# The heads stage takes its rows in half groups of two tiles

**Profile.** One profiled execution on the slowest core, in us unless ns is written; L12 is line 12 of the kernel. 1 busy time (PEld: TensorE's weight loads), 2 busy tenths in 40 slices (PEclk: granted clock), 3 DMA queues, 4 the chain that ended last, 5 costly groups with the idle time before them and its releaser, 6 DMA issues.

```text
span 1056.8 us, 14563 instructions
## 1 busy us (share of the span) xinstructions
PE 815.1 (77%) x5027; PEld 551.5 (52%) x5027; DVE 655.7 (62%) x1850; ACT 372.7 (35%) x746; POOL 359.1 (34%) x490
## 2 busy tenths in 40 slices
PE   2727999356877788887989499788798998994374
PEld 1716888223444444443359466568343665773363
DVE  4683222347677777754977668996467338996321
ACT  2123444035555565661441534342200234441210
POOL 5324442565454442203854101102000004544254
PEclk9857999758989999998999599895899888996597
DMA  8506775100000000000000000000000050002220
GB/s 207 221 0 197 203 220 166 38 12 11 11 9 11 1 1 2 1 2 1 0 1 2 0 1 1 1 1 1 1 0 0 1 160 0 1 1 80 65 60 28
DMA packets 51770, 45.44 MB, mean 43 GB/s; under 512 B 6804, under 2 KB 47655, under 8 KB 51442
## 3 DMA queue, kind: packets, MB, share of 16 engines
q1 hardware_dynamic: 48146, 36.91, 11.9%
q0 software_dynamic: 3552, 7.61, 2.7%
HBM read 36.90 MB, written 7.80 MB: 42 GB/s over the span
## 4 chain that ended last, share of the span: by engine, by line
PE 56%; DVE 23%; issue 8%; POOL 6%; ACT 4%; DMA 3%; POOLq 0%; SPq 0%; DVEq 0%; ACTq 0%
PE psum L2388 6%; PE psum L1095 4%; PE psum L2013 3%; PE psum L1386 3%; PE psum L2603 3%; PE psum L2633 2%; DVE stats L149 2%; DVE XN L163 2%; PE psum L583 2%; PE psum L1363 2%; PE psum L1300 2%; PE psum L255 2%; DVE scratch L1627 2%; PE psum L1106 2%; DVE XN L1928 2%
## 5 line engine op out<-in xcount | busy, mean ns | idle before, releaser
L1627 DVE TENSOR_REDUCE scratch<-psum 128x2 f32<-128x512 f32 (+1 forms) x160 | 107.6, 686 | 62.5 <-PE psum L1343 40.9
L1545 ACT ACTIVATE scratch<-psum 128x512 f32<-128x512 f32 x160 | 94.0, 602 | 94.9 <-PE psum L1363 93.4
L219 POOL TENSOR_SCALAR veps<-moments 128x4 f32<-128x4 f32 x44 | 8.6, 195 | 306.9 <-DVE moments L152 303.0
L255 PE MATMUL psum<-ident,XN 128*128 128x128 f32 x144 | 31.3, 361 | 57.3 <-DVE XN L163 48.8
L876 DVE SCALAR_TENSOR_TENSOR scratch<-psum,b_block_bias,scratch 128x256 f32<-128x256 f32 (+1 forms) x48 | 18.6, 429 | 74.1 <-ACT scratch L1020 69.7
L943 POOL DMA_INDIRECT scratch<-pair_rows,b_gather_at x39 | 39.2, 1004 | 71.2 <-PE psum L1068 44.4
L2388 PE MATMUL psum<-late,scratch 128*128 128x512 f32 x128 | 58.4, 619 | 5.7 <-DVE routing_wide L2331 5.0
L2537 POOL TENSOR_TENSOR scratch<-scratch,arena 128x1024 f32<-128x1024 f32 x16 | 30.4, 1901 | 92.0 <-DVE arena L2757 92.0
L1343 PE MATMUL psum<-arena 128*128 128x512 bf16 x128 | 52.0, 414 | 5.1 <-ACT arena L1525 3.0
L1363 PE MATMUL psum<-scratch,arena 128*128 128x256 bf16 x256 | 50.6, 281 | 6.4 <-ACT scratch L1531 4.4
L255 PEld LDWEIGHTS psum<-ident,XN 128*128 128x128 f32 x144 | 22.0, 188 | 64.0 <-issue 31.1
(11 more groups left out here) (441 smaller groups left out, 2052.6 us busy)
## 6 DMA issues: line engine op xcount, KB each, us to landing
arena<-in_L_ffn_w SPq DMA_DIRECT2D x72, 128.0 KB
arena<-in_L_ffn_wg SPq DMA_DIRECT2D x24, 256.0 KB
wide<-in_L_xattn_Wkv SPq DMA_DIRECT2D x1, 2048.0 KB
wide<-in_L_ffn_W SPq DMA_DIRECT2D x1, 2048.0 KB, 8.7
late<-in_L_ffn_W SPq DMA_DIRECT2D x8, 256.0 KB, 6.3
pair_results<-scratch SPq DMA_DIRECT2D x15, 128.0 KB
X<-in_x SPq DMA_DIRECT2D x2, 512.0 KB, 5.0
C<-in_ctx SPq DMA_DIRECT2D x2, 512.0 KB, 6.6
```

The source lines that it names most:

```text
L255: last = t.transpose(c.bank[self.banks[g % 2]][:, i * P:(i + 1) * P], self.src[:, GROUP * g + i, :], c.ident[:])
L1545: a.activation(out, bank[3 + e % 2][:, :], ACT.Exp).then_inc(s["exp"], 1)
L1627: v.tensor_reduce(out, bank[m % 3][:, :].rearrange("p (h t) -> p h t", t=n), AX.X, ALU.max, negate=True).then_inc(s["maxed"], 1)
```

**Timings so far.**

| | before |
|---|---|
| time, median of 3 runs | 1058.12 us (1058.01 to 1060.27) |
| profiled execution, its own time | 1058.48 us |
| span of the profile | 1056.8 us |
| busy PE / DVE / ACT / POOL | 815.1 / 655.7 / 372.7 / 359.1 us |
| chain that ended last | PE 56%, DVE 23%, issue 8%, POOL 6%, ACT 4%, DMA 3% |

**Computes.**

```python
# second block, its end: two expert results per row, weighted, added to x
x = x + w1 * result[slot1] + w2 * result[slot2]
# third block, the "heads" stage, for each of 8 batches
xn = (x - mean(x)) / sqrt(var(x) + eps)
q, k, v = split(xn @ Wqkv)                   # 16 heads of 8
k, v = concat(k, context_k), concat(v, context_v)
p = softmax(q @ k.T * 8 ** -0.5)             # 256 x 320, per head
x = x + gate * (p @ v @ Wproj + b_proj)
```

**Change tried.** Statistics, inverse roots, normalising, transposing and copying can now go by halves of two tiles; the counts of the semaphores are doubled accordingly, and other stages still use whole groups. The heads stage uses halves throughout: half 0 is gathered, added, normalised and transposed first, half 1 follows while the first batch is prepared, and each of the loops 0 to 5 brings in half b + 2, where before the loops 0, 2 and 4 brought in a whole group each. GpSimd takes a half's inverse roots straight behind the key split, ahead of the loop's last two gathers, and adds the projection's bias by halves. The first batch's two copies of turned queries move from ScalarE to VectorE, and TensorE turns the first of them earlier. The core of the diff:

```diff
     def pool_group(self, g_, g):
+        self.invert(g_, GROUP * g, GROUP * g + GROUP)
+
+    def pool_half(self, g_, g, half):
+        self.invert(g_, GROUP * g + 2 * half, GROUP * g + 2 * half + 2)
+
+    def invert(self, g_, a, b):
+
         c = self.c
-        a, b = GROUP * g, GROUP * g + GROUP
-        g_.wait_ge(c.moments_done, GROUP * (self.group(g) + 1))
+        g = a // GROUP
+        within = b - GROUP * g
+        halves = 2 * self.group(g) + within // 2
+        g_.wait_ge(c.moments_done, GROUP * self.group(g) + within)
         g_.tensor_scalar(c.veps[:, a:b], c.moments[:, a:b, 1], self.mul, self.add,
-                         ALU.mult, ALU.add).then_inc(c.veps_done, 1)
-        g_.wait_ge(c.veps_done, self.group(g) + 1)
+                         ALU.mult, ALU.add).then_inc(c.veps_done, (b - a) // 2)
+        g_.wait_ge(c.veps_done, halves)
         g_.tensor_tensor(c.rstd[:, a:b], c.veps[:, a:b], c.minus_half[:, a:b],
-                         ALU.pow).then_inc(c.rstd_done, 1)
+                         ALU.pow).then_inc(c.rstd_done, (b - a) // 2)
...
+    def pe_halves(self, t, first, count):
+
+        c, g, n = self.c, first // 2, self.per_group
+        t.wait_ge(self.ready, self.base + (n * (first + count) // 2 if n > 1 else n * (g + 1)))
         if g >= 2:
             self.wait(t, g - 1)
-        for i in range(GROUP):
-            last = t.transpose(c.bank[self.banks[g % 2]][:, i * P:(i + 1) * P],
-                               self.src[:, GROUP * g + i, :], c.ident[:])
-        last.then_inc(c.transposed, 1)
+        for j in range(2 * first, 2 * (first + count)):
+            i = j % GROUP
+            last = t.transpose(c.bank[self.banks[g % 2]][:, i * P:(i + 1) * P], self.src[:, j, :], c.ident[:])
+        last.then_inc(c.transposed, count)
...
+    def act_halves(self, a, first, count):
+
+        c, g, half = self.c, first // 2, CHUNK // 2
+        a.wait_ge(c.transposed, 2 * self.before + first + count)
+        at = first % 2 * half
+        a.activation(self.dst[:, first * half:(first + count) * half],
+                     c.bank[self.banks[g % 2]][:, at:at + count * half],
+                     ACT.Copy).then_inc(c.turned_done, count)
...
         self.bias_sum.dve(v, c.X, s["added"])
-        for i in range(GROUP):
-            self.add_results(v, 0, i)
-        self.next.norm.stats(v, 0, self.all_in(v, 0))
-
-    def add_results(self, v, g, i):
+        for half in range(2):
+            if half:
+                self.next.norm.normalize(v, 0, 0)
+            self.add_results(v, half)
+
+    def landed(self, eng, half):
+
+        eng.wait_ge(self.c.gathered[half % NG], self.c.gathered_before[half % NG] - 64 * (1 - half // NG))
+
+    def add_results(self, v, half):
 
         c, s, own, r = self.c, self.s, self.own, self.c.routing
-        j = GROUP * g + i
-        if i == 0:
-            v.wait_ge(c.gathered[g], c.gathered_before[g])
-            v.wait_ge(s["added"], NG + GROUP * g)
-        own.link(v, v.scalar_tensor_tensor(c.X[:, j, :], self.results[g][:, 0, i, :], r.rows(4)[:, j:j + 1],
-                                           c.X[:, j, :], ALU.mult, ALU.add))
-        v.scalar_tensor_tensor(c.X[:, j, :], self.results[g][:, 1, i, :], r.rows(5)[:, j:j + 1], c.X[:, j, :],
-                               ALU.mult, ALU.add).then_inc(s["added"], 1)
-
-    def all_in(self, v, g):
-        v.wait_ge(self.s["added"], NG + GROUP * (g + 1))
+        g, tiles = half // 2, range(2 * half, 2 * half + 2)
+        self.landed(v, half)
+        v.wait_ge(s["added"], NG + 2 * half)
+        for j in tiles:
+            i = j % GROUP
+            own.link(v, v.scalar_tensor_tensor(c.X[:, j, :], self.results[g][:, 0, i, :], r.rows(4)[:, j:j + 1],
+                                               c.X[:, j, :], ALU.mult, ALU.add))
+            v.scalar_tensor_tensor(c.X[:, j, :], self.results[g][:, 1, i, :], r.rows(5)[:, j:j + 1], c.X[:, j, :],
+                                   ALU.mult, ALU.add).then_inc(s["added"], 1)
+        v.wait_ge(s["added"], NG + 2 * half + 2)
+        self.next.norm.tile_stats(v, tiles)
...
         self.next.context_keys(g, 0)
         for u in range(self.RING):
             g.wait_ge(self.written[u], 16 * self.uses(u))
-        self.gather_results(g, 0, 0, 2 * GROUP)
-        self.gather_results(g, 1, 0, GROUP)
-
-    def gather_results(self, g, q, first, count):
+        self.gather_results(g, 0, 0, 4)
+        self.gather_results(g, 1, 0, 2)
+        self.next.norm.pool_half(g, 0, 0)
+        self.gather_results(g, 1, 2, 2)
+        self.gather_results(g, 2, 0, 2)
...
-        def landed(q, count):
-            g.wait_ge(c.gathered[q], c.gathered_before[q] - 16 * (2 * GROUP - count))
-
-        def bias(q):
-            self.norm.wait_normed(g, GROUP * (q + 1))
-            rows = c.X[:, GROUP * q:GROUP * q + GROUP, :]
-            g.tensor_tensor(rows, rows, bc(self.b_proj[:, None, :], (P, GROUP, D)), ALU.add).then_inc(s["biased"], 1)
-
-        self.norm.pool_group(g, 0)
+        def bias(half):
+            self.norm.wait_normed(g, 2 * half + 2)
+            rows = c.X[:, 2 * half:2 * half + 2, :]
+            g.tensor_tensor(rows, rows, bc(self.b_proj[:, None, :], (P, 2, D)), ALU.add).then_inc(s["biased"], 1)
+
         self.load.wait(g)
         own.link(g, g.tensor_scalar(self.b_proj[:], self.b_proj[:], c.gates[:, 1:2], None, ALU.mult))
         keys(0)
-        gather(g, 1, GROUP, GROUP)
+        self.norm.pool_half(g, 0, 1)
+        gather(g, 2, 2, 2)
         bias(0)
-        landed(1, 2 * GROUP)
+        self.before.landed(g, 2)
         context_values(0)
         for b in range(1, B):
-            group, part = 2 + (b - 1) // 2, GROUP * ((b - 1) % 2)
+            half = b + 2
             self.context_keys(g, b)
             context_values(b)
-            if group < NG:
-                gather(g, group, part, 1)
+            bias(b)
+            if half < 2 * NG:
+                gather(g, half, 0, 1)
             queries(b)
-            if group < NG:
-                gather(g, group, part + 1, 1)
+            if half < 2 * NG:
+                gather(g, half, 1, 1)
             keys(b)
-            if group < NG:
-                gather(g, group, part + 2, 2)
-                landed(group, part + GROUP)
-            if b % 2 and (b + 1) // 2 < NG:
-                self.norm.pool_group(g, (b + 1) // 2)
-                bias((b + 1) // 2)
+            if b + 1 < 2 * NG:
+                self.norm.pool_half(g, (b + 1) // 2, (b + 1) % 2)
+            if half < 2 * NG:
+                gather(g, half, 2, 2)
+                self.before.landed(g, half)
...
-            self.norm.turn.wait(t, b // 2 + 1)
+            self.norm.turn.wait_halves(t, b + 1)
...
+            if at == 0 and first:
+                turns.pe_halves(t, 1, 1)
             if at == 1:
                 if late:
                     t.wait_ge(s["masked"], min(4 * b + 2, 4 * B))
-                    turns.wait(t, min(b // 2 + 1 + b % 2, NG))
+                    turns.wait_halves(t, min(b + 2, 2 * NG))
...
-            if at == 18 and b % 2 == 0 and b // 2 + 1 < NG:
+            if at == 18 and b + 2 < 2 * NG:
                 t.wait_ge(s["masked"], 4 * (b + 1) + 2)
-                turns.pe_group(t, b // 2 + 1)
+                turns.pe_halves(t, b + 2, 1)
 
         turns = self.norm.turn
-        turns.pe_group(t, 0)
+        turns.pe_halves(t, 0, 1)
         t.wait_ge(s["ones_set"], 1)
         project(0, 0, 0)
         project(0, 1, 1)
         turn_keys(0, 0, 3)
+        turn_queries(0, 0, 2)
         turn_context_keys(0, 5)
         turn_keys(0, 1, 4)
-        turn_queries(0, 0, 2)
         t.wait_ge(s["masked_v"], 2)
         turn_queries(0, 1, 3)
...
-            if at == 19 and b % 2 == 0 and b // 2 + 1 < NG:
-                turns.act_group(a, b // 2 + 1)
+            if at == 19 and b + 2 < 2 * NG:
+                turns.act_halves(a, b + 2, 1)
...
-        turns.act_group(a, 0)
+        turns.act_halves(a, 0, 1)
...
-        copy_queries(0, 2)
-        copy_queries(1, 3)
+        turns.act_halves(a, 1, 1)
...
-        self.norm.normalize(v, 0)
...
-            group = b // 2 + 1
-            if b % 2 == 0 and group < NG:
-                if at in (4, 5, 6, 7):
-                    self.before.add_results(v, group, at - 4)
-                if at == 7:
-                    self.norm.stats(v, group, self.before.all_in(v, group))
-                if at in (14, 16):
-                    self.norm.normalize(v, group, (at - 14) // 2)
+            half = b + 2
+            if half < 2 * NG:
+                if at == 5:
+                    self.before.add_results(v, half)
+                if at == 14:
+                    self.norm.normalize(v, half // 2, half % 2)
 
         v.wait_ge(s["ones_set"], 1)
         v.wait_ge(s["split"], 6)
         self.split_queries(v, own, self.rest[:, 0], self.Q[0])
         v.memset(self.Q[0][:, :, 6, 0:3], 0.0).then_inc(s["q_rows"], 1)
```

(81 more changed lines are left out.)

**Effect.** The kernel now needs 1.1% less time.

| | before | changed |
|---|---|---|
| time, median | 1058.07 us (1057.71 to 1060.27) | 1047.01 us (1044.67 to 1048.22) |
| ratio, 95% interval | | 0.9886 [0.9866, 0.9906] |
| profiled execution, its own time | 1058.48 us | 1046.77 us |
| busy PE / DVE / ACT / POOL | 815.1 / 655.7 / 372.7 / 359.1 us | 810.7 / 657.4 / 370.9 / 366.8 us |

The account below looks back on a forecast made before the run. The prediction took the heads stage's start to be bound by GpSimd's serial string; -7.8 at the start, -1 for roots, +1.3 for gathers and some tenths of overlap made -8 us: 1050.0 us, range 1046.0 to 1054.5.

Parts of the forecast that it names:

- GpSimd's serial string at the start: Heads stage start: eight gathers 1.30 us apart, add, normalising, key split and later gathers on GpSimd bound the stage; nothing at peak.
- four gathers fewer: Heads stage start: the first half needs four gathers, so its add starts 5.2 us earlier.
- 1 us gained by earlier roots: Batch 1, loop 0: roots taken straight behind the key split remove VectorE's 1.33 us wait at 249.41, about 1 us more.
- 1.3 us lost by one more loop with gathers: Loops: one more loop carries gathers between the query and key splits, costing about 1.3 us.
- The term that was mis-sized: Heads stage start: batch 1's query split should start near 225.8 instead of 233.56, 7.8 us earlier.
- the first key split: GpSimd at the stage's start: should begin near 208.9 instead of 216.10, 7.2 us gained.
- the smaller pieces: Later loops: same work in smaller pieces, a four-tile add's loop becoming two with half each; counted as 0.
- the price of the four-tile add: Loops: one with four tiles' add takes 33 us with 25.87 us of VectorE, against 31 us with 21.20 without.
- The feared way to slower: Eight loops: two-tile add and copy ahead of projection stall each 1.5 us, 12 us total, ending near 1062 us; slower, chance 0.06.

**Why the prediction was right.**

**The main cause.** The kernel became faster because the first batch's rows are ready after four gathers and a two-tile pass instead of eight gathers and a four-tile pass. With the start alone taken back to a whole group the kernel took 1053.5 us, against 1047.0 and 1046.75 us for the changed kernel: some 6.5 us of the 11.1, or 6.4 to 7.1 when each is read against the kernel before that was measured beside it (1057.5 us beside the run with the start taken back). That run put back the whole start at once; how its parts share is read from the trace alone. There the first add, counted from the first gather of results, moved from 11.74 to 6.53 us, and the first normalising from 17.07 to 9.79, and with the start taken back to 17.47. Of the gain in the trace, 9.9 to 10.2 us are there when ScalarE splits batch 2's projected rows, the mark at which loop 1 begins (70.47 us from the first gather before, 60.61 and 60.30 after in two profiles). Outside the heads stage the two kernels spend 763.7 and 764.7 us, so all of the gain lies in it.

**Where the forecast held.** It named GpSimd's serial string at the start as the bound: gathers 1.30 us apart, then roots, key split, more gathers, query split. The trace agrees: four gathers fewer bring the first add forward by 5.2 us, as forecast; in loop 0 TensorE still waits 4.89 us for GpSimd's query split; and putting the first copies of queries back on ScalarE moved the first score block by 3.3 us but batch 2 by only 1.6. The prediction said 1050 us and meant 8 us; it was 11.1 us. That the sum came so near is in part luck: two of its terms, 1 us gained by earlier roots and 1.3 us lost by one more loop with gathers, did not show and nearly cancel.

**The term that was mis-sized.** The start was priced at 7.8 us, to GpSimd's query split of batch 1; counted from the first gather it gave 10.1 us (41.41 to 31.29). Of the 2.3 us between them, 1.0 lies ahead of the first key split (8.2 us gained instead of 7.2) and 1.35 between it and the query split (15.5 us instead of the 16.9 that the forecast left). Two things in this string turned out shorter than in the kernel before, each of them twice. The roots took 0.72 and 0.73 us for two tiles, where four tiles took 1.04. And a gather that follows the roots came 0.19 and 0.20 us behind them, where 0.79 us of idle time stood ahead of the gathers behind the key split; with the roots of the loops put back behind the gathers this idle time was 0.77 us again. The forecast does not say how it priced either. If it took the old lengths (added up along the lines of the kernel before, its start of the first key split comes out with them), that is an estimated 1.8 of the 2.3 us; the rest is spread over small gaps.

**The term that was not there.** One microsecond was forecast for taking the roots ahead of the gathers. With the roots put back behind the gathers VectorE waited 0.91 us again, but the next batch started at the same mark (60.35 us against 60.61 and 60.30) and the time was 1047.28 us. The rows of half 2 (the two tiles of batch 2) are needed only four steps later: TensorE transposed them 3.5 us after they were normalised, and had waited for ScalarE before that. So the wait was covered.

**The loops.** A loop is here the stretch from one batch's row split to the next one's. The forecast set the smaller pieces at nothing and 1.3 us for one more loop with gathers. Loop 2, which added four tiles, went from 33 to 31 us, and back to 33 with whole groups; but the loop without an add is the shorter for it: loops 2 and 3 together took 64.4 us before, 63.3 with the late groups whole again, and 61.8 and 63.3 us in two profiles with halves. With the late groups whole the time was 1047.19 us, so the halves gave nothing that the measurement, which resolves about 2 us, can show. The forecast read the 33 us against 31 as the price of the four-tile add. A good half of that difference goes with TensorE's clock: loop 4, with a four-tile add too but no gathers, took 31.7 us with TensorE busy for 25.7 us at a granted clock of 0.95, where loop 2 had 26.8 us at 0.90; and a loop with halves took 30.9 us at 0.94 and 32.4 at 0.89. The forecast's 1.3 us are not visible either: that loop (from batch 5's to batch 6's row split) took 31.73 us before, with a four-tile add in it, and 32.34 and 31.43 in two profiles of the same changed kernel.

**The feared way to slower** was a two-tile add in one step and a copy ahead of each projection, 1.5 us in each of eight loops. From batch 2's to batch 7's row split the changed kernel took 153.0 and 155.2 us, against 155.8 before: there is no such cost.

**What stays open.** With the start taken back to a group, 4.0 us of gain remain (ratio 0.9960 [0.9945, 0.9976]). In its trace 3.3 us of them are there at batch 2's row split already (67.21 us from the first gather against 70.47), so most of the rest, too, is gained ahead of loop 1. Its query split of batch 1 is 2.0 us earlier than before, with two gathers ahead of it instead of four, and its first score block 2.8 us earlier, with the copies on VectorE. The copies put back alone moved the time by 1.1 us, which is within the uncertainty. How the 4 us divide over copies, spread gathers and loops was not settled.

**What to carry to other kernels.**

Where a stage waits for a serial string of small operations on one engine, count what the first unit of work really needs, let only that pass first, and put the rest behind it; count the small operations at the size that they will have. A wait that the chain of waits names is worth its length only if the work behind it is needed at once: about half of the 3.3 us of late copies and all of the 0.91 us of late roots were covered. Cutting later work into evener pieces evens out the loops, but the sum over two neighbouring loops is what counts; and before a difference between two loops is put down to their work, compare the granted clock of the two stretches.

**What the runs showed of the hardware.**

- The landing of one 64 KB gather issued by GpSimd is not constant: 2.67 us from its start in the changed kernel (216.22 to 218.89) and 4.0 us for the same gather with the copies on ScalarE (214.99 to 219.0); in four further profiles the gather at this place took 2.50 to 2.60 us. The Trainium skill, "DMA: Bandwidth & Descriptors", section "Anatomy of one DMA — SWDGE (gpsimd) path", fits such a transfer as 2.0 us plus its bytes over 436e3, and puts the fixed part down mostly to completion; by it 64 KB would take an estimated 2.15 us. The chain's 2.55 us is of that order, and the 4.0 us are not explained by it.
- Two profiles of the same kernel differ in one loop by 1.5 us (30.86 and 32.38), with a granted TensorE clock of 0.94 and 0.89 in that stretch and TensorE busy for 25.26 and 26.78 us with the same 252 matmuls, so that more of the second one ran at the lower level of 1.2 GHz. Single profiles cannot be compared more finely than that.
